# Moving the load of the output weights ahead of the second chunk's x, and that chunk's layernorm statistics one tile later

**Profiler page.** The page is one execution under the profiler, slowest core; times in us unless marked ns, Lnnn a source line. Parts: engine busy times, 40 slices in busy tenths (PEclk is TensorE's granted clock), DMA queues, the critical chain, the costliest instruction groups (busy, mean ns, idle before and its releaser), DMA issues.

```text
span 827.0 us, 16157 instructions
## 1 busy us (share of the span) xinstructions
PE 794.2 (96%) x5927; PEld 350.2 (42%) x5927; DVE 606.6 (73%) x1743; ACT 473.6 (57%) x633; POOL 172.0 (21%) x214
## 2 busy tenths in 40 slices
PE   5989999999999999999999999999999999999998
PEld 3545444444444444444444434344343334343333
DVE  6837888643232464464599999999999999996546
ACT  7424384332232222232688888888888788887540
POOL 3223222233434333333300000000000003530000
PEclk9999999999999999999999999999999999999999
DMA  7474422259202101101222122222215233642736
GB/s 267 143 214 158 141 102 77 104 139 302 90 1 89 65 1 39 63 2 39 77 68 66 57 60 73 81 80 68 81 53 168 69 106 104 199 152 101 229 127 221
DMA packets 71104, 88.40 MB, mean 107 GB/s; under 512 B 26898, under 2 KB 37150, under 8 KB 70512
## 3 DMA queue, kind: packets, MB, share of 16 engines
q1 hardware_dynamic: 70992, 87.36, 32.8%
q0 software_dynamic: 32, 0.01, 0.0%
HBM read 51.15 MB, written 35.93 MB: 105 GB/s over the span
## 4 chain that ended last, share of the span: by engine, by line
PE 73%; DVE 15%; DMA 5%; issue 4%; ACT 1%; POOL 1%; SPq 0%; DVEq 0%; ACTq 0%
PE psum L1562 13%; PE psum L1519 9%; PE psum L1585 9%; PE psum L1586 9%; DVE mx L1237 9%; PE psum L1596 5%; PE psum L1597 5%; PE psum L1537 4%; DVE mshown L1233 3%; PE psum L1411 3%; PE psum L1413 3%; PE psum L1412 3%; PE psum L1546 2%; PE psum L1621 1%; PE psum L1623 1%
## 5 line engine op out<-in xcount | busy, mean ns | idle before, releaser
L951 ACT ACTIVATE probs<-psum,exp_scale 128x1024 f32<-128x1024 f32 (+1 forms) x320 | 310.2, 1028 | 66.2 <-PE psum L1546 46.3
L1233 DVE CUSTOM_DVE_ANT_0 mshown<-psum,ahead 128x384 bf16<-128x384 f32 (+3 forms) x512 | 220.2, 487 | 2.7 <-PE psum L1519 0.4
L1519 PE MATMUL psum<-QKs 51*128 51x512 f16 (+3 forms) x768 | 183.6, 332 | 12.6 <-DVE mx L1237 6.3
L1562 PE MATMUL psum<-probs,Vs 128*32 128x512 f32 (+3 forms) x1536 | 162.0, 510 | 0.2 <-ACT probs L951 0.2
L1237 DVE TENSOR_REDUCE mx<-psum 128x1 f32<-128x512 f32 x256 | 157.7, 681 | 3.5 <-PE psum L1519 2.5
L1537 PE MATMUL psum<-QKs 53*128 53x512 f16 (+3 forms) x768 | 138.1, 330 | 3.1 <-ACT probs L951 3.0
L1585 PE MATMUL psum<-X,room 128*128 128x512 f16 (+1 forms) x352 | 133.6, 380 | 0.0
L1586 PE MATMUL psum<-X,room 128*128 128x512 f16 (+1 forms) x352 | 133.4, 379 | 0.0
L1519 PEld LDWEIGHTS psum<-QKs 51*128 51x128 f16 x768 | 51.6, 93 | 146.8 <-DVE mx L1233 74.8
L983 ACT ACTIVATE room<-psum,gate_half 128x512 f32<-128x512 f32 (+1 forms) x44 | 30.2, 687 | 101.4 <-PE psum L1586 101.4
L1260 DVE SCALAR_TENSOR_TENSOR room<-room,psum 128x512 f32<-128x512 f32 (+1 forms) x44 | 30.2, 687 | 63.1 <-ACT room L983 63.1
(11 more groups left out here) (166 smaller groups left out, 963.0 us busy)
## 6 DMA issues: line engine op xcount, KB each, us to landing
o_scr<-osum SPq DMA_DIRECT2D x32, 256.0 KB, 3.1
QKs<-q_scr SPq DMA_DIRECT2D x96, 64.0 KB
QKs<-k_scr SPq DMA_DIRECT2D x96, 64.0 KB
q_scr<-qk_stage SPq DMA_DIRECT2D x16, 256.0 KB, 2.6
k_scr<-qk_stage SPq DMA_DIRECT2D x16, 256.0 KB, 2.2
v_scr<-v_stage SPq DMA_DIRECT2D x16, 256.0 KB, 2.1
Vs<-v_scr SPq DMA_DIRECT2D x16, 256.0 KB
probs<-in_L_attn_x SPq DMA_DIRECT2D x4, 1024.0 KB, 11.0
```

The lines of the kernel that those rows point to most:

```text
L951: nc.scalar.activation(probs[n % PSLOTS][:, 2 * pair:2 * pair + 2, 0:COLS[n]], s_bank[pair][:, :, 0:COLS[n]], ACT.Exp, scale=exp_scale[:, ...
L1233: last = nc.vector.tensor_tensor_reduce(out=mshown[tiles_read(at) % 2][:, cols], in0=m_bank[bank][:, cols], in1=ahead[:, CH - keys:], scal ...
L1519: last = nc.tensor.matmul(tile[:, hh, :], Qs[s][rows, pair + hh, qb * P:(qb + 1) * P], Ks[s][rows, pair + hh, k0:k0 + keys], start=(hh == ...
L1562: last = nc.tensor.matmul(pv_bank[32 * h:32 * h + 32, CH - cols:CH], Vs[s][:, kb, h::QH], probs[n % PSLOTS][:, h, at:at + cols], start=(kb ...
```

**Starting point.**

| what | value |
| --- | --- |
| measured time, median of 3 | 829.93 us (829.28 to 832.33) |
| the profiled execution's own time | 828.85 us |
| its span | 827.0 us |
| TensorE busy | 794.2 us, 96% |
| VectorE busy | 606.6 us, 73% |
| ScalarE busy | 473.6 us, 57% |
| GpSimd busy | 172.0 us, 21% |
| granted TensorE clock | 0.995 |
| queue of the data transfers, share of 16 engines | 32.8% |

**Task.**

```python
xn = _layernorm(x, axis=-1)
s = _L0_attn_ref(xn, w_qkv, b_qkv, w_out, b_out)   # qkv = xn @ w_qkv.T + b_qkv, softmax(q k / 4 + alibi) v, @ w_out.T + b_out
g = _silu(_L0_ffn_ref(xn, w_gate, w_up, w_down))
return x + s * g
```

**Modification.** The load of `w_out` is issued among the first loads, after the other weights and the bias and before the x of chunk 1. It was issued between the stores of k tiles 6 and 7 of chunk 0. In chunk 0, each of the five steps of the next chunk's layernorm and the square root stand one tile later.

```diff
-        LN_AT = [[1, 2, 2, 3, 4], [2, 3, 4, 5, 6], [1, 2, 2, 3, 4]]
-        ROOT_AT = [2, 4, 2]
+        LN_AT = [[2, 3, 3, 4, 5], [2, 3, 4, 5, 6], [1, 2, 2, 3, 4]]
+        ROOT_AT = [3, 4, 2]
...
                     rows = slice(DO * (m - 4), DO * (m - 3))
                     sp.dma_start(DN[rows], w_down.rearrange("j o d -> o j d")).then_inc(ffn_loaded, 16)
-                elif m == 6:
-                    sp.dma_start(wslot[3], w_out.rearrange("(t p) d -> p t d", p=P)).then_inc(w_loaded[3], 16)
...
             sp.dma_start(bv_row[:], b_qkv[2 * D:3 * D].partition_broadcast(P)).then_inc(bv_loaded, 16)
+            sp.dma_start(wslot[3], w_out.rearrange("(t p) d -> p t d", p=P)).then_inc(w_loaded[3], 16)
             next_x(1)
```

**Estimate beforehand.** The prediction took TensorE, 96% busy, to set the time, with only its idle time to win: 829.93 - 2.35 (wait at chunk 1) - 0.2 (statistics) = 827.4 us, range 825.9 to 829.9 us.

**Effect.** About level: a run takes 0.35% less time than it did.

The changed kernel takes 826.38 us (median of 20 runs, 825.06 to 827.47) against 829.2 us for the kernel before in the same comparison (median of 20, 826.4 to 833.34). The ratio is 0.9965, 95% interval 0.9954 to 0.9976: 0.35% faster, or 2.9 us (829.2 x 0.0035), with 2.0 to 3.8 us inside the interval.

A forecast was written before the change was run, and what follows sets the result against it.

The forecast's parts named there:

- The store is earlier by 3.6 us: Chunk 0's first v store: taking 1.05 MB out of its queue at 294 GB/s lands it 3.6 us earlier, near 51.1 us.
- TensorE gains 2.35 us: Start of chunk 1: TensorE, free at 53.97 us, no longer waits for VectorE's last split of x, taking 2.35 us off.
- The load costs nothing at its new place: First 20 us: no cost expected, since VectorE does not touch chunk 1's x until 29.04 us, later still after the change.
- The statistics one tile later save 0.2 us: Chunk 0: 2.47 us of VectorE work leaves the front of the weight split TensorE awaits 0.89 us; 0.2 us counted, an estimate.
- The normalisation ends just in time for the first transposition of x: Layernorm's last step, 2.31 us, moves from 38.01 to about 41.6 us, ending near 43.9 us, just ahead of that transpose.
- the feared way to a slower kernel: Later layernorm ends after TensorE wants to transpose x and holds back the last k casts: new wait some 3 us, 830.8 us.
- The gain lasts: Behind chunk 1 the order of work is the same and TensorE stays busy, so the gain stays to the end.

**Why the prediction was right, and where its terms missed.**

**The main cause.** The 1 MB load of the output weights lay ahead of the first v store among the transfers. That store returned its buffer late, VectorE took the third v tile at 54.69 us, and TensorE stood idle for 2.35 us ahead of chunk 1. With the load moved, the tile is taken at 51.61 us and the idle time is gone. Moving the load alone, with the statistics left where they were, removed the idle time too (826.66 us against 828.86 us, ratio 0.9979) and brought chunk 1 forward by 2.78 us, counted from TensorE's first transposition of v weights; moving the statistics alone left an idle time of 2.72 us (829.54 us, ratio 1.0022). Giving each v tile its own buffer and moving nothing also removed it, which shows that the buffer was the way by which the load reached TensorE; that rests on the trace, as the timing of this kernel is unclear (ratio 0.9984, 0.9966 to 1.0001).

**The store is earlier by 3.6 us: right in kind, a little too large.** The forecast divided 1.05 MB by the 294 GB/s at which the transfers ran. The tile behind the store came 3.08 us earlier (54.69 to 51.61), and the store landed 4.1 us after its issue and no longer 6.9 us. One reason is that 294 GB/s, the mean from 46 to 50 us, was not the most that these transfers reached: from 50 to 52 us they ran at 390 GB/s. Cutting the load in two showed besides that such a quotient isn't a price per byte: with half of it at the old place the time from the store's issue to the use of its buffer grew from 4.21 to 4.72 us, and with all of it to 7.63 us (the statistics moved in all three). The transfers of this stretch are busy for only 0.57 of the time without the load and for 0.99 with it, so an estimate is that the first half filled idle time.

The Trainium skill, in "DMA: Bandwidth & Descriptors", section "Queues, rings and completion order", says that SyncE has one row of rings, one on each of the 16 engines, and that each engine consumes descriptors in ring order. By that rule a store's descriptors have their turn after those issued ahead of them, and the traces agree: the load, issued at 45.19 us, landed 6.6 us later, at 51.8 us, and the first v store behind it landed only at 54.6 us. The median of the chunk's four v stores, from issue to landing, was 4.2 us with the load ahead of them and 2.6 us without it. No run tried the load just behind the store, so how much of the delay is order and how much is shared bandwidth stays open.

**TensorE gains 2.35 us: right in kind, its exact size by luck.** The gain was forecast as the idle time and not as the whole advance of the store, because TensorE was otherwise free at 53.97 us. It started chunk 1 at 53.98 us, but two errors cancel in that. Products follow each other every 0.22 us, so without the wait the first of chunk 1 would have stood near 53.82 us (the last product began at 53.60 us): the delay was 2.50 us. And in these two executions the kernel after comes later to the last v product, 28.01 us after the first transposition of v weights against 27.90 us. Counted from that transposition, chunk 1 came 2.50 - 0.11 = 2.39 us earlier.

**The load costs nothing at its new place: nothing speaks against it, but it isn't shown.** The load was issued at 6.35 us and landed 12.5 us later, near 18.9 us, well ahead of the first use of chunk 1's x. The share of the transfers in the first 16 us rose from 0.79 to 0.89, and TensorE's first transposition of v weights stands at 25.75 us against 25.70 us. Single executions spread too far for more: it stands at 25.75, 26.44 and 26.75 us in the three kernels with all or half of the load at the new place, and at 25.70, 26.20 and 25.37 us in the other three.

**The statistics one tile later save 0.2 us: wrong, in sign too.** The forecast took the 2.47 us of statistics for what delayed the weight split that TensorE waited 0.89 us for. They had filled a time in which VectorE could do nothing else: its next cast needed the buffer of a q store that landed near 31.5 us in either kernel. Without them VectorE stood idle for 2.63 us, the cast came at 31.69 us as before (31.66 us), and TensorE's wait stayed at 0.87 us. Placed behind that cast, the statistics then delayed the next one, from 34.38 us to 35.08 us, and TensorE's next weight transposition came 3.37 us after the one before it instead of 3.08 us. That step is 3.37 us in all three kernels with the statistics moved and 3.08 or 3.09 us in the other three, so some 0.3 us of cost is well supported. Up to chunk 1 the later place costs 0.39 us beside the moved load and 0.51 us without it, from single executions that differ by up to 0.30 us where the order of work is the same.

**The normalisation ends just in time for the first transposition of x: right.** It was forecast to end near 43.9 us and ended at 43.62 us (41.31 + 2.31); TensorE transposed at 44.46 us and waited for nothing there. So the feared way to a slower kernel, a new wait at that transposition, did not come about. The cast of k tile 6 was held back (43.54 us against 43.09 us), but with the load gone no wait of TensorE came of it.

**The gain lasts: right.** From the first product of chunk 1 to the first of the feed-forward layer all six kernels need 104.08 to 104.10 us, and the layer begins 2.35 us earlier than before (158.06 against 160.41 us).

**The total.** Forecast were 827.4 us, from 829.93 us less 2.55 us; measured were 826.38 us against 829.2 us, a ratio of 0.9965 or 2.9 us, with 2.0 to 3.8 us inside the interval. The forecast of 2.55 us lies in it, of which 0.2 us has the wrong sign. Counted from the first transposition of v weights, the trace shows 2.40 us up to the feed-forward layer, which is 2.79 us of the load less 0.39 us of the statistics. The other half microsecond can't be told from spread: from the layer's first product to the end of the span it takes 666.6 us before and 666.2 us after, and 665.2 to 670.5 us in the four kernels of the experiments, in single executions.

The timings of the two halves don't add up to that of the whole: the load alone gave a ratio of 0.9979, the statistics alone 1.0022, and both together 0.9965. The traces up to the layer do nearly add up (2.79 us won and 0.50 us lost, against 2.40 us together). Why the statistics alone cost 0.7 us or more by the timing (ratio 1.0022, 1.0008 to 1.0037) stays open.

**What to carry to other kernels.**

A load issued among stores is paid for where the stores' buffers are awaited, even if the load itself is wanted much later: look up what each large transfer lies ahead of, and move it to a stretch in which nobody waits for a store, or give the store more buffers. The gain goes by the delay of the engine that sets the end, here 2.50 us from the step between its products (2.35 us shown as idle), and not by the time of the transfer, here put at 3.6 us. Before moving work out of an engine's way, check that the engine would have had something else to do: work that fills a wait is free where it stands.

**What was not expected of the hardware.**

The delay of a store is not proportional to the bytes ahead of it: 0.5 MB cost it 0.51 us and 1 MB 3.42 us (4.21, 4.72 and 7.63 us from its issue to the use of its buffer, with the statistics moved in all three).

And the time at which TensorE gets to its first transposition of v weights differed by 1.4 us (25.37 to 26.75 us) between single executions of kernels that are alike up to there or have one more load among the first; this spread is over half the effect under study. In the latest of them, 26.75 us, with half of the load moved, the granted clock was 0.74 from 14 to 16 us and 0.50 from 16 to 18 us, its 1.2 GHz level, and products stood 0.43 us apart in place of 0.22 us; it was back at 1.00, 2.4 GHz, from 20 to 22 us. TensorE had been busy for 0.94 of the 2.00 us from 12 to 14 us before the fall. With the whole load moved alone it was busy for 1.04 us in the same stretch and kept 1.00, and still came to that transposition at 26.44 us.
